# Vision tower of two layers on one core: norms staggered by stream, constant products in TensorE's waits, a padded copy of v moved

## The chip, the cores and the metric

The kernel runs on one core of a Trainium2 chip. The metric is the device time of one execution in microseconds (us), as the median of several runs. The core's engines are TensorE (PE: matmuls and transposes into PSUM banks; PEld is its loading of weights), VectorE (DVE), ScalarE (ACT), GpSimd (POOL) and SyncE (SP, which issues DMAs). Each has its own list of instructions, in the order in which the program writes them, and they wait for one another through semaphores.

## The reference

32 images become 37 tokens each of 256 channels (1184 tokens). Then two layers follow, each an attention block and an expert block, both with a layernorm ahead and added back.

```
h = layernorm(patches(x) @ W + b, cls token first, + pos) * gamma + beta
h = h + rwkv(layernorm(h))       # token shift, lora mix, r k v w, wkv6 scan, layernorm, @ W_o
h = h + moe0(layernorm(h))       # 8 experts, top 2, silu(x w1) w2
h = h + diff_attn(layernorm(h))  # 8 heads of two softmaxes, a0 - lam a1, rms, @ Wout
h = h + moe1(layernorm(h))       # 32 experts, top 6, silu(gate) * up, down, and a shared expert
layernorm(x) = (x - mean) * rsqrt(var + 1e-5)
```

## The kernel before

Channels lie on the partitions in two halves (`KH`), tokens along the free axis. The tokens are cut into four streams of eight images, 296 columns each, and each stream has two PSUM banks of its own, `c.ps[s][:, 0, :]` and `c.ps[s][:, 1, :]`. The program is a row of phases, each built by one function and closed by a barrier of all engines: `phase_tokens` (0 to 126 us of the profiled span), `phase_wkv` (127 to 221), `phase_blocks` (221 to 497, the experts of layer 0 in 26 blocks of 128 rows), `phase_qkv` (498 to 566), `phase_pairs` (567 to 634, the attention of 16 pairs of images) and `phase_tail` (634 to 1044, out projection, norm and the experts of layer 1).

A layernorm runs through three engines for each stream: TensorE multiplies by a constant 1/256 matrix (`norm_mean_pe`, L123, 4 matmuls of 296 columns with the passes of f32), VectorE centres (L146), ScalarE squares (L151), TensorE takes the variance (`norm_var_pe`, L132, in 16 matmuls in the trace that stream one column each), ScalarE takes the root (L156), VectorE forms a diagonal (L161, L164), TensorE spreads it over the partitions (`norm_spread_pe`, L140), and VectorE scales (L170). `in_turn` (L183) writes every stage for all four streams before the next stage. `staggered` (L173) writes step t: each stage with lag l for stream t - l, the greatest lag first. Which of the two is used sets only the order on each engine.

In `phase_tokens` TensorE does the patch embedding (L323), norm `n0`, norm `n1`, `lora` (L341), `mix` (L352) and `project` (L360, L366), all in turn; VectorE's `mix_input` is the scale of `n1`. At the end of the phase `bonus` products (L390) go to VectorE (L514). `phase_wkv` starts with one ScalarE activation that copies the v of the tokens into a padded layout in the unused end of `c.raw_all` (L811, tile `raw<-v`), and TensorE's first transposes, `turn` (L640), wait for it; then come `head_sums` (L693) and VectorE's products (L745, L765, L773, L788, L790, L755). In `phase_blocks` the norm `ny` is in turn; `project_y` (L1083), the residual add (L1212), norm `nx` and the router logits (`tile_logits`, L1099) are staggered. Transposes of the rows (L1107), ranks (L1113, L1117), the inverse of the routing (L1126, after VectorE's chain up to L915), the loop over blocks (L1143, L1153, L1165) and transposes back (L1185, after the last block's rows have returned from DRAM) follow. In `phase_qkv` the norm `nm` and the projections (`project`, L1743, groups 0 to 5) are in turn; ScalarE rounds the normed x to `hi` (L1763) and VectorE takes the rest, `lo` (L1785). `phase_pairs` has its stages (`scores` L1866, `turn` L1875, `weigh_v` L1883) in a sweep of its own. In `phase_tail` VectorE divides by the rms (L1349), `turn_o` (L1451) and `project_o` (L1460) feed a staggered norm `nx`, the logits (L1472), and then the experts (L1491, L1504).

Two lines for the orders:

```
for t in range(STREAMS + max(lag for lag, stage in stages)):          # staggered
    for lag, stage in sorted(stages, key=lambda x: -x[0]):
        if 0 <= t - lag < STREAMS: stage(t - lag)
for lag, stage in stages:                                             # in_turn
    for s in range(STREAMS): stage(s)
```

Of the kernel before, what the change touches and what calls it, by code (L numbers as in the profile page):

```python
# [21 lines left out]
P = 128  # L22
# [83 lines left out]
def wait_alone(c, eng, sem, value):  # L106


    eng.wait_ge(sem, value)
    eng.sem_inc(c.passed, 1)  # L110

# [119 lines left out]
def phase_tokens(nc, c):  # L231
    with ExitStack() as ctx:
# [33 lines left out]
        start_ready, zero_ready = sem("start_ready"), sem("zero_ready")  # L266
        padded, left_step, reach_step, keys_step, keys_done = (
# [9 lines left out]
        with nc.Block() as block:  # L277
# [34 lines left out]
            def _(pe):  # L312
# [43 lines left out]
                def project(f, s):  # L356
# [6 lines left out]
                    else:  # L363
                        for m in range(KH):
# [5 lines left out]
                in_turn([(0, embed)] + norm_stages_pe(pe, c, n0, 1, tokens_of) + norm_stages_pe(pe, c, n1, 4, residual_of) +  # L370
                          [(7, lora), (8, lambda s: mix(0, s)), (9, lambda s: project(0, s))])
# [15 lines left out]
                for s in S2:  # L387
# [3 lines left out]
                    last.then_inc(bonus_mm, 1)  # L391

            @block.vector
            def _(dve):
# [46 lines left out]
                def apply_mix(f, s):  # L441
# [3 lines left out]
                    for k in range(KH):  # L445
# [4 lines left out]
                in_turn([(0, tokens)] + norm_stages_dve(dve, c, n0, 1, tokens_of, residual) +  # L450
                          norm_stages_dve(dve, c, n1, 4, residual_of, mix_input) + [(8, lambda s: apply_mix(0, s))])
# [66 lines left out]
            def _(act):  # L518
# [8 lines left out]
                in_turn(norm_stages_act(act, c, n0, 1) + norm_stages_act(act, c, n1, 4) + [(7, tanh_mix)])  # L527
# [40 lines left out]
def phase_wkv(nc, c):  # L568
# [8 lines left out]
    with ExitStack() as ctx:  # L577
# [18 lines left out]
        v_pad = c.raw_all[:, 2 * RAW - ROWS * BLK:2 * RAW].rearrange("p (r x) -> p r x", x=BLK)  # L596
# [6 lines left out]
        v_copied = sem("v_copied")  # L603
# [21 lines left out]
        with nc.Block() as block:  # L625
            @block.tensor
            def _(pe):
                pe.wait_ge(c.scan_tables_loaded, 16)

                def turn(n):  # L630

                    if n < GROUPS:
                        g, source = n, v_pad
                        pe.wait_ge(v_copied, 1)
# [89 lines left out]
                while done < NP:  # L724
                    head_sums(done)
                    done += 1

# [82 lines left out]
            def _(act):  # L810
                act.activation(v_pad[:, :, :], v[:, :, 0:BLK], ACT.Copy).then_inc(v_copied, 1)  # L811
# [148 lines left out]
def phase_blocks(nc, c, tag, experts):  # L960
# [7 lines left out]
    with ExitStack() as ctx:  # L968
# [46 lines left out]
        with nc.Block() as block:  # L1015
# [56 lines left out]
            def _(pe):  # L1072
# [30 lines left out]
                in_turn(norm_stages_pe(pe, c, ny, 0, y_of))  # L1103
                staggered([(3, project_y)] + norm_stages_pe(pe, c, nx, NX_LAG, residual_of) + [(NX_LAG + 3, tile_logits)])
# [15 lines left out]
                last.then_inc(ranked, 1)  # L1120

# [6 lines left out]
                last.then_inc(inverted, 1)  # L1128
                def invert_gates():
# [166 lines left out]
def phase_tail(nc, c, weights):  # L1296
# [9 lines left out]
    NX_LAG = 3  # L1306
# [840 lines left out]
```

## Time and profile before

| | us |
|---|---|
| runs (3) | 1043.19, 1048.92, 1050.86 |
| median | 1048.92 |
| the profiled execution | 1046.63 |
| its span | 1044.8 |
| TensorE busy in the span | 938.8 (90%) |
| VectorE, ScalarE, GpSimd busy | 540.0, 276.9, 280.8 |
| mean granted clock of TensorE | 0.911 |

The span is that of the one profiled execution; 1.8 us of its time lie around the span. In the page's slices a digit 9 is 90% or more of full speed, so a 5 is half. The busy time of TensorE is modelled, and a busy engine need not be one at its peak.

### The profile page before, as it was taken

Reading aid. Unit: us, or ns where it says so; the run is one execution under the profiler, and the core shown is the slowest. Engines: PE = TensorE matmul, PEld = TensorE weight load, DVE = VectorE, ACT = ScalarE, POOL = GpSimd, SP = SyncE. Lnnn points to the kernel's source line nnn. Section 1 sums busy time; section 2 is a strip of 40 time slices with the busy share of each in tenths; the row PEclk is TensorE's granted clock in tenths of the full one; section 3 lists DMA queues with packets and bytes.
Section 4 is the critical chain, followed back from the end, with each engine's and each line's share of the span. In section 5 each row is a group of like instructions: output and inputs, shape, how many; then the busy total and the mean of one; then the engine's idle time right before and its main releaser. Section 6 shows DMA issues by size and latency. Waiting matters only on the chain. (4 is left out here: it accounts for less than half of the span.)

```text
span 1044.8 us, 20427 instructions
## 1 busy us (share of the span) xinstructions
PE 938.8 (90%) x8471; PEld 837.1 (80%) x8471; DVE 540.0 (52%) x912; ACT 276.9 (27%) x474; POOL 280.8 (27%) x198
## 2 busy tenths in 40 slices
PE   8989896679499999996896886999999999999997
PEld 6856564467389999995784886888999999999997
DVE  1657799256620211101401896256666766776764
ACT  0322230021112111110334773222222232222221
POOL 0026300000135544532000776132222422322320
PEclk9888998568599999998798896989899999999999
DMA  8000000000589999983000001102233233233211
GB/s 293 2 1 0 1 3 4 4 28 1 196 334 322 321 340 315 339 279 70 2 1 1 3 1 61 61 1 100 77 107 123 77 110 119 83 111 112 77 47 47
DMA packets 22790, 108.98 MB, mean 104 GB/s; under 512 B 4645, under 2 KB 12517, under 8 KB 17221
## 3 DMA queue, kind: packets, MB, share of 16 engines
q0 software_dynamic: 8736, 61.35, 17.1%
q1 hardware_dynamic: 13988, 46.69, 13.1%
q8 instruction: 50, 0.82, 0.3%
q14 instruction: 16, 0.12, 0.0%
HBM read 100.50 MB, written 7.52 MB: 103 GB/s over the span
## 5 line engine op out<-in xcount | busy, mean ns | idle before, releaser
L1491 PE MATMUL tail_ps<-hi,wqkv_hi 128*128 128x392 f32 (+1 forms) x408 | 107.8, 346 | 0.0
L1491 PE MATMUL tail_ps<-hi,wqkv_lo 128*128 128x392 f32 (+1 forms) x408 | 107.4, 345 | 0.0
L1491 PE MATMUL tail_ps<-lo,wqkv_hi 128*128 128x392 f32 (+1 forms) x408 | 107.2, 344 | 0.0
L1153 PE MATMUL moe_ps<-moe_xt,moe_wt_area 128*128 128x128 f32 x832 | 98.8, 278 | 0.0
L1153 PEld LDWEIGHTS moe_ps<-moe_xt,moe_wt_area 128*128 128x128 f32 x832 | 96.7, 195 | 0.1
L1242 DVE TENSOR_SCALAR moe_yb<-moe_ps,row_gates 128x256 f32<-128x256 f32 x26 | 12.6, 484 | 160.7 <-PE moe_ps L1165 160.7
L1165 PE MATMUL moe_ps<-moe_wt_area,moe_hid 128*128 128x256 f32 x416 | 93.9, 380 | 0.0
L1625 DVE TENSOR_TENSOR tail_hlo<-tail_oT,tail_hhi 128x784 fp32r<-128x784 f32 (+1 forms) x51 | 66.9, 1311 | 47.6 <-ACT tail_hhi L1563 47.6
L1414 POOL CAST wqkv_hi<-raw 128x1536 fp32r<-128x1536 f32 x17 | 27.1, 1594 | 226.6 <-PE tail_ps L1504 226.6
L1165 PEld LDWEIGHTS moe_ps<-moe_wt_area,moe_hid 128*128 128x128 f32 x416 | 77.3, 191 | 9.3
L1563 ACT ACTIVATE tail_hhi<-tail_oT 128x784 fp32r<-128x784 f32 (+1 forms) x51 | 44.1, 865 | 131.6 <-DVE tail_oT L1637 126.3
L1633 DVE TENSOR_TENSOR tail_oT<-tail_ps,tail_oT 128x392 f32<-128x392 f32 (+1 forms) x96 | 54.0, 563 | 47.8 <-PE tail_ps L1491 47.8
L1561 ACT ACTIVATE tail_oT<-tail_ps 128x392 f32<-128x392 f32 (+1 forms) x102 | 50.5, 497 | 104.9 <-PE tail_ps L1491 104.8
L1491 PEld LDWEIGHTS tail_ps<-hi,wqkv_hi 128*128 128x128 f32 x408 | 76.2, 191 | 0.2 <-POOL lo L1427 0.2
L1491 PEld LDWEIGHTS tail_ps<-hi,wqkv_lo 128*128 128x128 f32 x408 | 76.0, 191 | 0.0
L1491 PEld LDWEIGHTS tail_ps<-lo,wqkv_hi 128*128 128x128 f32 x408 | 75.7, 190 | 0.0
L1416 POOL TENSOR_TENSOR wqkv_lo<-raw,wqkv_hi 128x1536 fp32r<-128x1536 f32 x17 | 71.0, 4175 | 1.4
L1292 ACT ACTIVATE moe_hid<-moe_ps 128x512 f32<-128x512 f32 x52 | 30.9, 597 | 148.1 <-PE moe_ps L1153 148.1
L1037 POOL DMA_INDIRECT moe_wt_area<-in_blocks,weight_rows x26 | 25.7, 989 | 154.5 <-DVE weight_rows L894 146.9
L1050 POOL DMA_INDIRECT sums<-moe_yb,add_rows x26 | 41.7, 1605 | 67.3 <-DMA sums<-moe_yb,add_rows 60.0
L1504 PE MATMUL tail_ps<-tail_hhi,wqkv_hi 128*128 128x392 f32 (+1 forms) x204 | 54.3, 348 | 6.0 <-DVE h L1644 6.0
L1504 PE MATMUL tail_ps<-tail_hlo,wqkv_hi 128*128 128x392 f32 (+1 forms) x204 | 53.9, 346 | 0.0
(329 smaller groups left out, 1684.1 us busy)
## 6 DMA issues: line engine op xcount, KB each, us to landing
raw<-in_moe SPq DMA_DIRECT2D x17, 768.0 KB, 4.2
tail_stream_area<-gate_rows SPq DMA_DIRECT2D x8, 1184.0 KB, 5.6
y<-gate_rows SPq DMA_DIRECT2D x8, 1184.0 KB, 5.7
x_rows<-raw SPq DMA_DIRECT2D x5, 256.0 KB, 2.2
moe_wt_area<-sums SPq DMA_DIRECT2D x5, 256.0 KB, 4.0
raw<-in_wqkv SPq DMA_DIRECT2D x1, 1024.0 KB, 5.3
r<-in_patches SPq DMA_DIRECT2D x2, 432.0 KB, 4.5
k<-in_patches SPq DMA_DIRECT2D x1, 864.0 KB, 5.9
```

What stands on the lines that cost most here:

```text
L1050: pool.indirect_dma_start(c.sums[:, :], bass.IndirectOffsetOnAxis(ap=c.add_rows[:, b:b + 1], axis=0), yb[b % YB][:, :], None, compute_op=A ...
L1153: last = pe.matmul(pu[b % 2][j // 4][:, j % 4, :], up_at(wt[b % WB], k, j), xt[b % 2][:, k, :], start=(k == 0), stop=(k == KH - 1))
L1165: last = pe.matmul(pd[b % 2][:, 0:C], hid[b % 2][:, j, :], down_at(wt[b % WB], j), start=(j == 0), stop=(j == UP - 1))
L1292: act.activation(hid[b % 2][:, 4 * q:4 * q + 4, :], pu[b % 2][q][:, :, :], ACT.Silu).then_inc(hid_ready, 1)
L1414: pool.tensor_copy(whi[b], raw[b][:, 0:WIDTH]).then_inc(w_hi, 1)
L1416: pool.tensor_tensor(wlo[b], raw[b][:, 0:WIDTH], whi[b].bitcast(F32), ALU.subtract).then_inc(w_split, 1)
L1491: last = pe.matmul(pu[j][:, 0:w], up_at(wt[b], k, j), xt[:, k, at], start=(n == 0), stop=(n == 5))
L1504: last = pe.matmul(pd[:, m, 0:w], down_at(wt[b], j, m), xt[q][:, j, 0:w], start=(n == 0), stop=(n == 3 * DOWN - 1))
L1561: act.activation(act_out[q][:, j, 0:w], pu[2 * j][:, 0:w], ACT.Silu).then_inc(act_done, 1)
L1563: act.activation(hhi[q][:, :, 0:w], hid[q][:, :, 0:w], ACT.Copy).then_inc(hi_ready, 1)
L1625: dve.tensor_tensor(hlo[q][:, :, 0:w], hid[q][:, :, 0:w], hhi[q][:, :, 0:w].bitcast(F32), ALU.subtract).then_inc(hid_split, 1)
L1633: dve.tensor_tensor(act_out[q][:, a, 0:w], pu[2 * a + 1][:, 0:w], act_out[q][:, a, 0:w], ALU.mult).then_inc(multiplied, 1)
```

## The change

A helper `keep_warm` is new, with a constant bf16 tile `c.warm` of ones (GpSimd sets it at the start): it issues so many matmuls of 256 columns into a PSUM bank that nothing reads then. It is called in `phase_tokens` (3 after each variance of `n1`, 3 after each `lora`, 14 at the end), in `phase_wkv` (20 at the end), in `phase_blocks` (3 after each variance of `ny`, 4 after the logits of streams 1 to 3, 72 after the ranks, 30 after the inverse, 80 after the last block), in `phase_qkv` (3 after each variance), in `phase_pairs` (32 at the start, 12 after each of the first four `scores`, 16 at the end) and in `phase_tail` (46 at the start, 4 after the logits of streams 1 to 3). Before the 14, the 72 and the last 16 it waits for `bonus_done`, `rows_done` and `topped`. Norm `n0` is staggered with the embedding, `ny` with `project_y` and `nx` in one list, and the norm of `phase_qkv` with group 0 of the projections at lag 4. The padded copy of v moves to ScalarE's list in `phase_tokens`, after v has been evacuated, and ScalarE waits for it at the phase's end.

```diff
+def keep_warm(pe, c, bank, times):
+    rows = bank.shape[0]
+    for i in range(times):
+        pe.matmul(bank[:, 0:2 * P], c.warm[:, 0:rows], c.warm[:, :], start=True, stop=True)
...  phase_tokens, tensor
-                in_turn([(0, embed)] + norm_stages_pe(pe, c, n0, 1, tokens_of) + norm_stages_pe(pe, c, n1, 4, residual_of) +
-                          [(7, lora), (8, lambda s: mix(0, s)), (9, lambda s: project(0, s))])
+                def filled(stage, half=1):
+                    def both(s):
+                        stage(s)
+                        keep_warm(pe, c, c.ps[s][:, half, :], 3)
+                    return both
+                staggered([(0, embed)] + norm_stages_pe(pe, c, n0, 1, tokens_of))
+                pe.wait_ge(warm_ready, 1)
+                mean, var, spread = (stage for lag, stage in norm_stages_pe(pe, c, n1, 4, residual_of))
+                in_turn([(4, mean), (5, filled(var)), (6, spread), (7, filled(lora)), (8, lambda s: mix(0, s)), (9, lambda s: project(0, s))])
...
+                pe.wait_ge(bonus_done, 1)
+                keep_warm(pe, c, c.ps[0][:, 0, :], 14)
...  vector and scalar: n0 staggered, n1 in turn, as above
...  scalar, in the loop that evacuates
+                        if (f, s) == (3, 1):
+                            act.wait_ge(evacuated, 3 * STREAMS)
+                            act.activation(c.v_pad[:, :, :], by_row(c.v)[:, :, 0:BLK], ACT.Copy).then_inc(v_copied, 1)
+                act.wait_ge(v_copied, 1)
...  gpsimd
+                pool.memset(c.warm[:, :], 1.0).then_inc(warm_ready, 1)
...  phase_wkv
-                        g, source = n, v_pad
-                        pe.wait_ge(v_copied, 1)
+                        g, source = n, c.v_pad
...
+                keep_warm(pe, c, pq[:, 3, :], 20)
...
-                act.activation(v_pad[:, :, :], v[:, :, 0:BLK], ACT.Copy).then_inc(v_copied, 1)
...  phase_blocks, tensor
-                in_turn(norm_stages_pe(pe, c, ny, 0, y_of))
-                staggered([(3, project_y)] + norm_stages_pe(pe, c, nx, NX_LAG, residual_of) + [(NX_LAG + 3, tile_logits)])
+                def var_filled(s):
+                    var(s)
+                    keep_warm(pe, c, c.ps[s][:, 1, :], 3)
+                def logits_filled(s):
+                    tile_logits(s)
+                    if s:
+                        keep_warm(pe, c, c.ps[1][:, 1, :], 4)
+                staggered([(0, mean), (1, var_filled), (2, spread), (3, project_y)] +
+                          norm_stages_pe(pe, c, nx, NX_LAG, residual_of) + [(NX_LAG + 3, logits_filled)])
...
                 last.then_inc(ranked, 1)
+                pe.wait_ge(rows_done, 1)
+                keep_warm(pe, c, c.ps[0][:, 0, :], 72)
...
                 last.then_inc(inverted, 1)
+                keep_warm(pe, c, c.ps[0][:, 0, :], 30)
...  after the loop over blocks
+                keep_warm(pe, c, c.ps[2][:, 0, :], 80)
...  vector and scalar: ny and nx in one staggered list
...  phase_tail, tensor
+                keep_warm(pe, c, c.ps[3][:, 1, :], 46)
                 staggered([(0, lambda s: turn_o(0, s)), (1, lambda s: turn_o(1, s)), (2, project_o)] +
-                          norm_stages_pe(pe, c, nx, NX_LAG, residual_of) + [(NX_LAG + 3, logits)])
+                          norm_stages_pe(pe, c, nx, NX_LAG, residual_of) + [(NX_LAG + 3, logits_filled)])
...  phase_qkv, tensor
-                in_turn(norm_stages_pe(pe, c, nm, 0, residual_of) + [(3 + g, stage(g)) for g in range(GROUPS)])
+                staggered([(0, mean), (1, var_filled), (2, spread), (4, stage(0))])
+                in_turn([(4 + g, stage(g)) for g in range(1, GROUPS)])
...  scalar: round_x at lag 2 and group 0 at lag 4 staggered; vector: left_of_x at lag 3
...  phase_pairs, tensor
+                def scores_filled(t, b):
+                    scores(t, b)
+                    if isinstance(t, int) and t < 4:
+                        keep_warm(pe, c, o_ps[1], 12)
+                keep_warm(pe, c, o_ps[1], 32)
-                sweep(pe, [(1, scores), (4, turn), (5, weigh_v)])
+                sweep(pe, [(1, scores_filled), (4, turn), (5, weigh_v)])
+                pe.wait_ge(topped, PAIRS + 1)
+                keep_warm(pe, c, score[:, 0, :], 16)
```

## Rows read from the trace of the kernel before

**Rows 1.** The page's slices: the granted clock of TensorE, in tenths.

```profile
PEclk9888998568599999998798896989899999999999
```

**Rows 2.** Stretches of 2 us: sum, PE, PEld, DVE, ACT, POOL busy, PEclk, DMA.

```profile
230.00:232.00 2.00, 2.00 (x24) 2.00 (x24) 0.17 (x1) 1.88 (x4) 0.00 (x0) 0.71 0.04 8
...
250.00:252.00 2.00, 2.00 (x21) 1.76 (x20) 1.45 (x2) 0.26 (x1) 0.00 (x0) 1.00 0.00 0
...
262.00:264.00 2.00, 1.62 (x5) 0.77 (x4) 0.51 (x2) 0.77 (x1) 0.00 (x0) 0.50 0.00 0
...
270.00:272.00 2.00, 2.00 (x12) 1.94 (x10) 1.93 (x26) 1.49 (x3) 0.00 (x0) 0.55 0.66 224
...
690.00:692.00 2.00, 1.24 (x19) 1.13 (x17) 1.48 (x2) 1.54 (x2) 1.85 (x2) 0.91 0.00 0
```

**Rows 3.** Timeline of TensorE, first phase: start, duration, engine, line, tiles, [idle <-releaser].

```profile
24.53 5.98 PE L323 MATMUL tk_ps<-y,wtok 128*128 128x288 f32 x24
...
34.47 4.42 PE L132 MATMUL tk_ps<-mean_w,tk_sq 128*74 128x1 f32 x64
...
41.96 6.40 PE L123 MATMUL tk_ps<-h,mean_w 128*128 128x296 f32 x16
```

**Rows 4.** Timeline of VectorE around the first two phases.

```profile
53.49 0.76 DVE L170 TENSOR_TENSOR tk_xn<-key_area,tk_ps 128x592 f32<-128x592 f32 x1
...
125.63 0.78 DVE L514 TENSOR_TENSOR y<-tk_ps,v 128x592 f32<-128x592 f32 x1 [0.22 <-PE tk_ps L390]
...
134.65 0.53 DVE L745 TENSOR_TENSOR wkv_q<-r,k 128x352 f32<-128x352 f32 x1 [1.10 <-PE wkv_pa L693]
...
219.09 1.38 DVE L773 TENSOR_TENSOR y<-wkv_z,y 128x96 f32<-128x96 f32 x2
```

**Rows 5.** Timeline of ScalarE at the start of phase_wkv.

```profile
127.46 1.97 ACT L811 ACTIVATE raw<-v 128x2048 f32<-128x2048 f32 x1 [5.16 <-PEq L2032]
```

**Rows 6.** Timeline of TensorE in phase_blocks.

```profile
221.51 7.14 PE L123 MATMUL moe_ps<-y,mean_w 128*128 128x296 f32 x16 [3.71 <-PEq L2032]
...
228.49 6.07 PE L132 MATMUL moe_ps<-mean_w,moe_wt_area 128*74 128x1 f32 x64
...
264.49 3.58 PE L1099 MATMUL moe_ps<-router,moe_wt_area 128*128 128x8 f32 x16 [0.86 <-DVE moe_wt_area L170]
...
267.92 4.25 PE L1107 MATMUL moe_ps<-ident_p,moe_wt_area 128*128 128x128 f32 x20
...
282.36 1.16 PE L1126 MATMUL moe_ps<-moe_ids,moe_at_row 128*128 128x52 bf16 x20 [9.20 <-DVE moe_ids L915]
...
297.23 0.44 PE L1143 MATMUL moe_ps<-ident_p,moe_xb 128*128 128x128 f32 x2 [1.39 <-DMA moe_xb<-x_rows,take_rows]
...
491.87 4.91 PE L1185 MATMUL moe_ps<-ident_p,moe_wt_area 128*128 128x128 f32 x20 [9.99 <-DMA moe_wt_area<-sums]
```

**Rows 7.** Timeline of TensorE in phase_qkv.

```profile
498.21 4.22 PE L123 MATMUL qkv_ps<-h,mean_w 128*128 128x296 f32 x16 [1.43 <-PEq L2032]
...
511.57 0.86 PE L1743 MATMUL qkv_ps<-hi,wqkv_hi 128*128 128x296 f32 x2 [1.55 <-DVE lo L1785]
```

**Rows 8.** Timeline of VectorE in phase_qkv.

```profile
499.48 0.77 DVE L146 TENSOR_TENSOR pair_area<-h,qkv_ps 128x592 f32<-128x592 f32 x1 [2.44 <-PE qkv_ps L123]
```

**Rows 9.** Timeline of ScalarE in phase_qkv.

```profile
500.29 0.70 ACT L151 ACTIVATE pair_area<-pair_area 128x592 f32<-128x592 f32 x1 [24.68 <-DVE pair_area L146]
```

**Rows 10.** Timeline of TensorE at the start of phase_pairs.

```profile
568.02 1.20 PE L1866 MATMUL pr_score<-raw 32*64 32x37 f32 x64 [5.26 <-ACT raw L1901]
```

**Rows 11.** Timeline of VectorE at the start of phase_tail.

```profile
637.75 11.38 DVE L1349 TENSOR_TENSOR pair_area<-pair_area,o_ms 74x2048 f32<-74x2048 f32 x3
```

**Rows 12.** Chain of waits in phase_tail: start, duration, engine, tile, line, count.

```profile
644.60 7.11 PE tail_ps L1451 x32
...
660.50 1.04 PE tail_ps L123 x4
...
744.93 4.32 PE tail_ps L1491 x24
```

More of the change, by code:

```diff
@@ L448, in apply_mix @@
                     last.then_inc(mix_applied, 1)
-                in_turn([(0, tokens)] + norm_stages_dve(dve, c, n0, 1, tokens_of, residual) +
-                          norm_stages_dve(dve, c, n1, 4, residual_of, mix_input) + [(8, lambda s: apply_mix(0, s))])
+                staggered([(0, tokens)] + norm_stages_dve(dve, c, n0, 1, tokens_of, residual))
+                in_turn(norm_stages_dve(dve, c, n1, 4, residual_of, mix_input) + [(8, lambda s: apply_mix(0, s))])
                 def leave(p):
@@ L525, in tanh_mix @@
                     act.activation(tanh_m[s][:, :], c.ps[s][:, 0, 0:CH], ACT.Tanh).then_inc(tanh_ready, 1)
-                in_turn(norm_stages_act(act, c, n0, 1) + norm_stages_act(act, c, n1, 4) + [(7, tanh_mix)])
+                staggered(norm_stages_act(act, c, n0, 1))
+                in_turn(norm_stages_act(act, c, n1, 4) + [(7, tanh_mix)])
                 for s in S2:
@@ L1101, in tile_logits @@
                     last.then_inc(logits_ready, 1)
-                in_turn(norm_stages_pe(pe, c, ny, 0, y_of))
-                staggered([(3, project_y)] + norm_stages_pe(pe, c, nx, NX_LAG, residual_of) + [(NX_LAG + 3, tile_logits)])
+                mean, var, spread = (stage for lag, stage in norm_stages_pe(pe, c, ny, 0, y_of))
+                def var_filled(s):
[7 more added lines that the diff above has]
+                          norm_stages_pe(pe, c, nx, NX_LAG, residual_of) + [(NX_LAG + 3, logits_filled)])
                 for t in range(RT):
@@ L1216, in residual_of @@
                     return c.h[:, :, at[s]]
-                in_turn(norm_stages_dve(dve, c, ny, 0, y_of, affine))
-                staggered([(NX_LAG - 1, add)] +
+                staggered(norm_stages_dve(dve, c, ny, 0, y_of, affine) + [(NX_LAG - 1, add)] +
                           norm_stages_dve(dve, c, nx, NX_LAG, residual_of,
@@ L1265, in _ @@
             def _(act):
-                in_turn(norm_stages_act(act, c, ny, 0))
-                staggered(norm_stages_act(act, c, nx, NX_LAG))
+                staggered(norm_stages_act(act, c, ny, 0) + norm_stages_act(act, c, nx, NX_LAG))
                 act.wait_ge(exp_in, 1)
@@ L1474, in logits, with logits_filled @@
                     last.then_inc(logits_ready, 1)
+                def logits_filled(s):
+                    logits(s)
+                    if s:
+                        keep_warm(pe, c, c.ps[1][:, 1, :], 4)
+                keep_warm(pe, c, c.ps[3][:, 1, :], 46)
                 staggered([(0, lambda s: turn_o(0, s)), (1, lambda s: turn_o(1, s)), (2, project_o)] +
-                          norm_stages_pe(pe, c, nx, NX_LAG, residual_of) + [(NX_LAG + 3, logits)])
+                          norm_stages_pe(pe, c, nx, NX_LAG, residual_of) + [(NX_LAG + 3, logits_filled)])
                 def go_up(i, b, ch):
@@ L1755, in stage, with var_filled @@
                     return lambda s: project(g, s)
-                in_turn(norm_stages_pe(pe, c, nm, 0, residual_of) + [(3 + g, stage(g)) for g in range(GROUPS)])
+                mean, var, spread = (stage for lag, stage in norm_stages_pe(pe, c, nm, 0, residual_of))
+                def var_filled(s):
+                    var(s)
+                    keep_warm(pe, c, c.ps[s][:, 1, :], 3)
+                staggered([(0, mean), (1, var_filled), (2, spread), (4, stage(0))])
+                in_turn([(4 + g, stage(g)) for g in range(1, GROUPS)])
             @block.scalar
@@ L1775, in stage @@
                     return lambda s: take(g, s)
-                in_turn(norm_stages_act(act, c, nm, 0) + [(2, round_x)] + [(3 + g, stage(g)) for g in range(GROUPS)])
+                staggered(norm_stages_act(act, c, nm, 0) + [(2, round_x), (4, stage(0))])
+                in_turn([(4 + g, stage(g)) for g in range(1, GROUPS)])
                 act.wait_ge(lam_ready, 1)
@@ L1786, in left_of_x @@
                                       ALU.subtract).then_inc(lo_done, 1)
-                in_turn(norm_stages_dve(dve, c, nm, 0, lambda s: c.h[:, :, at[s]],
-                                        lambda s: norm_scale_dve(dve, c, nm, s, n[s], xn[s][:, :, :])) + [(2, left_of_x)])
+                staggered(norm_stages_dve(dve, c, nm, 0, lambda s: c.h[:, :, at[s]],
+                                          lambda s: norm_scale_dve(dve, c, nm, s, n[s], xn[s][:, :, :])) + [(3, left_of_x)])
                 dve.wait_ge(c.attn_loaded, ATTN_LOADS * 16)
@@ L1998, in tower @@
         c.ident_c = sb("ident_c", [GT, GT])
+        c.warm = sb("warm", [P, 2 * P], BF16)
         c.raw_all = sb("raw", [P, 2 * RAW])
```

4 lines of the change are left out of this document (2 added, 2 removed).

## The prediction

> **What bounds the kernel now.** I read the page first, then the granted clock by stretch, then each phase's timeline on the engine that ends it. TensorE is busy 90% of the span, and most of the span is block products that run at full clock: in the slices the dips below 9 lie at slices 4 and 6 to 8 (the norms and scan), 20, 22 to 24 (norm, qkv, pairs) [rows 1]. No product that carries the expert phases is touched. So the change can only work on the edges of phases and on TensorE's clock around them. The granted clock has two levels, 2.4 GHz (1.00) and 1.2 GHz (0.50). It falls where TensorE has long queues of one-column variance matmuls or thin spreads although its modelled busy time is 2.00 of 2 us: within 230 to 232 us (0.71), among variances; it stays at 1.00 where a staggered norm has the 296-column `project_y` in every step (250 to 252), and is at 0.50 at 262 to 264, once no such product is left in the steps; the same fall is at 690 to 692 in the tail [rows 2]. What a fall costs: four means take 4.22 us at full clock [rows 7] and 6.40 in a stretch mostly at half [rows 3]; four variances 4.42 [rows 3] against 6.07 [rows 6]. I price half clock as twice the duration of a TensorE item.
>
> Two facts decide the edits. A staggered norm is a chain, since the centring of stream s+1 stands in VectorE's list behind the diagonal of stream s, and the mean of s+1 behind the variance of s. One step costs mean 1.27 (498.21 to 499.48), centring 0.81 (to 500.29), squaring 0.76, variance 4.42/4 = 1.10 [rows 3, 7 to 9], and 0.36 for three constant products: 4.3 us. The pitch of a constant product: 24 products of 392 to 400 columns took 4.32 us [rows 12], 0.18 each, so 256 columns are 0.12, and 0.22 at half clock (an estimate from that row; below, 0.058 by the 20 bf16 products of 1.16 us [rows 6], which have 52 columns, as the lower end; above, 0.25, the pitch of the embedding's 24 in 5.98 us [rows 3]). In a step of 4.3 us TensorE thus streams for 1.05 + 0.36 and a spread, and the rest is variance or waiting. I expect the clock to fall in most of the staggered norms, not in all; for each I work out both ends, kept and lost, and take two thirds of the way to lost, since the rows with a norm alone [rows 2] are nearer to that.
>
> **phase_tokens.** Before, TensorE runs the embedding without a gap until 30.35 (24.53 + 5.98) [rows 3]. Staggered, the first norm's means and variances, and the waits between them, stand ahead of embed(3): steps 1 to 3 add 1.26 + 1.04, 0.2 + 1.03 + 1.04 and 0.6 + 1.03 + 1.04, some 7.2 us. The norm has the embeddings to hide behind, but its last stream only begins at 37.6, and its chain of mean to scale ends about 47.3, where before it was about 46.1: 1.2 late. Four times three constant products follow the variances of `n1`, all ahead of the first spread: 1.4. With 0.36 after lora(0) and 0.3 back for a kept clock, the kept end is +2.7; at half clock the products cost 1.3 more and two means and a variance about 1.5: +5.5. VectorE's first scale (53.49) [rows 4] should so start at 56 to 58.7. I take +4.6. The copy of v stands behind an evacuation and hides behind projections (ScalarE is 27% busy), 0; uncovered it is 1.97 [rows 5]. GpSimd's memset hides behind loads of patches. The 14 products at the end wait for the last bonus result and take 1.7 us from 125.6 on; VectorE ends 126.41 (125.63 + 0.78) [rows 4]: +0.8.
>
> **phase_wkv.** VectorE sets the pace of the first half, and its one gap, 1.10 us at 134.65, comes from the copy by way of `turn` and `head_sums` [rows 4, 5]: -1.1. The whole 1.97 can't be had, since VectorE had other work meanwhile. The 20 products end before VectorE's 220.47 (219.09 + 1.38) [rows 4], 0. With the 0.8 above: -0.3 for the pair.
>
> **phase_blocks.** With `ny` and `nx` in one list at full clock the logits come some 6.5 us earlier than at 268.1 (264.49 + 3.58) [rows 6]: means and variances of 7.14 + 6.07 us [rows 6], at half clock for much of it, now lie beside each other's waits. With the inverse at full clock (-0.5) and the transposes back (-0.5) the kept end is -7.5. Lost in the first steps, before any `project_y`, it gives back 4.4, at the end 1.9 more, and 0.5 elsewhere: -0.7. I take -3.0. The 72 constant products last 8.6 us and the wait they fill is 9.20, ending 282.36 [rows 6]: 0 with little to spare. The 30 lie ahead of a loop that waits for gathered rows (297.23 <- DMA) [rows 6], 0. The 80 take 9.6 of a gap of 9.99 [rows 6], 0. Fills that last longer than their wait are the second rival.
>
> **phase_qkv.** In turn, the norm was no chain: project began at 511.57 [rows 7]. Staggered, the last mean starts at 498.2 + 3 x 4.3 = 511.1, project(0,0) at about 512.2, and two spreads, a variance and fills (2.7 us) come between projections. Kept, that is +0.6 + 2.7 less 2.3 for projections that ran at half clock before (the product of 0.86 us [rows 7]): +1. Lost, three steps cost 2.4 more each, less what the first still has at full clock: +7. I take +5.
>
> **phase_pairs.** TensorE is idle 5.26 us ahead of 568.02 and the clock is low by then [rows 10]. 32 constant products start with the phase, about 566.9; some 20 at 0.22 and 12 at 0.12 are 5.8 us, so the first scores start at 572.8, 4.8 late. Nothing hides this. The first turns at full clock give back 1.1: +3.7, the second-largest term (ends: 32 x 0.058 = 1.9, no more than +0.8; 32 x 0.25 = 8.0, +5.9). The 16 at the end finish with VectorE: +0.1, in the same sum.
>
> **phase_tail.** VectorE's rms division ends 649.13 (637.75 + 11.38) [rows 11]; until then TensorE's transposes need not hurry. 46 products (5.5 us) fill the time before the first transposes. Before, 32 transposes took 7.11 us at half clock and the first mean started at 660.50 [rows 12]. Kept at full clock the mean comes at 653.9 (after 649.13, 16 transposes 1.8 and projections 3), -6.6, and the norm's end gains 1.8; logits' fills cost 0.4: -8. The transposes are of 74 rows, though, and variances come between: lost again at about 645, -3.3 and -0.8 and +0.3, -3.8. I take -5.2. The experts follow at full clock either way.
>
> **Sum.** 4.6 - 0.3 - 3.0 + 5.0 + 3.7 - 5.2 = +4.8 us. The profiled execution took 1046.63 (span 1044.8 and 1.8 around it), 2.3 under the median of the runs, 1048.92. 1046.63 + 4.8 = 1051.4. Its own range, between all kept and all lost with 3 more for spread of runs, is 1040 to 1060.
>
> **A rule weighed.** The clock rose within 270 to 272 us (0.55 there) [rows 2], after TensorE had run nothing but the 20 transposes of L1107 from 267.92 on [rows 6]. By the Trainium skill (TensorE: Matmul & The Clock Gate, Part 4: PE-mode transpose) transposes don't count as busy for the clock. By that rule the 72 products would begin at half clock.
>
> **Rivals.** (1) The constant products hold the clock at full in every staggered norm. For it: 250 to 252 at 1.00 [rows 2] with a norm in every step. Against: those steps hold 2.2 us of projections, twice what mean and fills hold per step. All kept ends: 2.7 - 0.3 - 7.5 + 1.0 + 3.7 - 8.0 = -8.4, 1038.2. (2) Slower: the products after the ranks outlast their wait. Place: the 72, with VectorE's chain through L915 to 282.36 as cover [rows 6]; from about 5 of them at half clock (72 x 0.12 + 5 x 0.10 = 9.1) TensorE is late for the inverse, and the gather of rows, which the block loop waits for, is late with it; all at half clock are 15.8, 6.6 late. With the clock lost in every norm (+11.4: 5.5 - 0.3 - 0.7 + 7.0 + 3.7 - 3.8) that is +18.0, 1064.6. For it: full clock at 272 came only just before [rows 2], and earlier logits shift that. (3) The clock doesn't rise before the 72 as it did at 271.8, because transposes alone now stand before them. As a mechanism of this kernel: some 27 start at half clock, 27 x 0.22 + 45 x 0.12 = 11.3 against 9.1, +2.2: 1053.6. The rule above says this; the row at 270 to 272 [rows 2] speaks against it. (4) The copy's removal gains nothing since later waits take its place: +1.1, inside the forecast's range.
>
> **Chances.** The forecast has 0.50, rival 1 0.25, rival 2 0.15, rival 3 with 4 0.10. A measurement tells about 1% from no change (10.5 us: under 1038.4 or over 1059.4). Faster: more than half of rival 1, and 0.08 of the forecast, 0.24. Slower: rival 2 and 0.06 of the forecast, 0.21. The same: 0.55. The range is 1036 to 1063: it holds the forecast, most of rival 1, rival 3, and the lower part of rival 2.
>
> **What would show it.** Right: the first `tk_xn` scale of VectorE at 56 to 59 us; VectorE's 1.10 us gap in phase_wkv gone; granted clock at 0.50 somewhere in each of the staggered norms; the first product of project in phase_qkv 14 to 20 us after the first mean, where it was 13.4; the first scores 5.9 us after the phase's start (1.1 before); the first mean of the tail some 21 to 23 us into its phase (26 before). Wrong: clock 1.00 through the norms (then rival 1), a gap ahead of L1126 that is gone with the inverse late (rival 2), or 32 products in phase_pairs much shorter than 5.8 us, which would take up to 3 us off.

## Result and profile after

The changed kernel takes 1057.32 us as the median of 20 runs (1048.29 to 1070.34), the kernel before 1048.09 in 20 runs beside it: ratio 1.0089, 95% interval 1.0062 to 1.0116, slower by 9.3 us with an interval of 6.5 to 12.2. The forecast was +4.8 us, 1051.4 in a range of 1036 to 1063. The 1051.4 was counted from the profiled execution of 1046.63; from the median of 1048.09 the same +4.8 is 1052.9.

The profiled execution took 1070.34 us, the longest of the 20 and 13 over their median, so its 23.7 us over the execution profiled before aren't the change's cost. The page's slices of the granted clock, after:

```profile
PEclk9886998668899999999699999789899999999999
```

Beside [rows 1], slice 11 (the end of phase_blocks' head) reads 8 for 5, slices 22, 23 and 25 read 9 for 8, 8 and 6, but slice 4 (80 to 107 us, the mixing loop) reads 6 for 8, slice 20 reads 6 for 7 and slice 26 reads 7 for 9. The mean granted clock is 0.924 against 0.911, and the kernel is slower. A higher clock where nothing waits for TensorE gains no time.

The timeline of TensorE in phase_tokens (start, duration, engine, line, tiles, count), and VectorE's first scale:

```profile
31.71 5.98 PE L334 MATMUL tk_ps<-y,wtok 128*128 128x288 f32 x24
...
37.53 0.66 PE L149 MATMUL tk_ps<-tk_diag,mean_w 74*128 74x296 f32 x2
...
46.19 5.75 PE L132 MATMUL tk_ps<-h,mean_w 128*128 128x296 f32 x16
...
52.81 0.49 PE L119 MATMUL tk_ps<-warm 128*128 128x256 bf16 x3
...
62.05 2.31 PE L352 MATMUL tk_ps<-xf,w_lora 128*128 128x296 f32 x4
```

```profile
59.25 0.77 DVE L179 TENSOR_TENSOR tk_xn<-key_area,tk_ps 128x592 f32<-128x592 f32 x1 [0.69 <-PE tk_ps L149]
```

The embedding of the last stream starts at 31.71 where it was 24.53, and ends at 37.69 where it was 30.5 [rows 3]; 4 variances now have three products of `c.warm` each between them, and the first scale comes at 59.25, 5.8 us after 53.49 [rows 4].

TensorE in phase_qkv, the steps of the staggered norm:

```profile
510.55 1.23 PE L132 MATMUL qkv_ps<-h,mean_w 128*128 128x296 f32 x4 [1.54 <-PEq L2094]
513.38 1.98 PE L141 MATMUL qkv_ps<-mean_w,pair_area 128*74 128x1 f32 x16 [1.59 <-ACT pair_area L160]
515.22 0.80 PE L119 MATMUL qkv_ps<-warm 128*128 128x256 bf16 x3
515.82 2.18 PE L132 MATMUL qkv_ps<-h,mean_w 128*128 128x296 f32 x4
...
522.23 2.18 PE L132 MATMUL qkv_ps<-h,mean_w 128*128 128x296 f32 x4
...
528.64 2.18 PE L132 MATMUL qkv_ps<-h,mean_w 128*128 128x296 f32 x4
530.19 0.90 PE L1788 MATMUL qkv_ps<-hi,wqkv_hi 128*128 128x296 f32 x2
```

The same in stretches of 2 us (sum, then PE, PEld, DVE, ACT, POOL busy, clock, DMA share, GB/s):

```profile
514.00:516.00 2.00, 2.00 (x15) 1.88 (x16) 0.28 (x2) 0.88 (x2) 0.00 (x0) 0.50 0.00 0
...
522.00:524.00 2.00, 2.00 (x7) 1.51 (x5) 0.64 (x2) 0.07 (x1) 0.00 (x0) 0.50 0.00 0
...
528.00:530.00 2.00, 2.00 (x8) 1.53 (x8) 0.64 (x2) 0.26 (x1) 0.00 (x0) 0.50 0.00 0
```

From the second mean on a step is 6.4 us (the first is 5.3) and not 4.3, since mean (2.18), variance (2.19) and the products (0.80) run at half clock from 513.6 on. The four means that took 4.22 us in turn [rows 7] now span 18.1 + 2.2, and the first projection starts 19.6 us after the first mean, where it was 13.4.

TensorE in phase_blocks and at the start of phase_pairs and phase_tail:

```profile
281.00 4.28 PE L1143 MATMUL moe_ps<-ident_p,moe_wt_area 128*128 128x128 f32 x20
...
285.58 8.03 PE L119 MATMUL moe_ps<-warm 128*128 128x256 bf16 x72
294.84 0.79 PE L1164 MATMUL moe_ps<-moe_ids,moe_at_row 128*128 128x52 bf16 x20 [1.22 <-DVE moe_ids L940]
...
495.52 8.90 PE L119 MATMUL moe_ps<-warm 128*128 128x256 bf16 x80
504.42 1.37 PE L1226 MATMUL moe_ps<-ident_p,moe_wt_area 128*128 128x128 f32 x8
...
586.61 6.35 PE L119 MATMUL pr_o<-warm 128*74 128x256 bf16 x32 [4.13 <-PEq L2094]
592.89 0.87 PE L1919 MATMUL pr_score<-raw 32*64 32x37 f32 x64
...
657.68 5.18 PE L119 MATMUL tail_ps<-warm 128*128 128x256 bf16 x46 [0.90 <-PEq L2094]
663.29 2.01 PE L1490 MATMUL tail_ps<-ident_f,pair_area 74*128 74x74 f32 x16 [0.42 <-DVE pair_area L1388]
...
672.40 6.71 PE L1499 MATMUL tail_ps<-tail_oT,w_out 128*128 128x296 f32 x16
678.95 3.69 PE L1490 MATMUL tail_ps<-ident_f,pair_area 74*128 74x74 f32 x32
682.48 1.21 PE L132 MATMUL tail_ps<-h,mean_w 128*128 128x296 f32 x4
```

The 72 take 8.03 us, 0.11 each, and 1.22 us of waiting are left before the inverse, which went from 1.16 [rows 6] to 0.79: they cost nothing. The 80 after the last block take 8.90 in a wait that was 9.99 [rows 6]. The 32 take 6.35 us at mostly half clock, and the scores follow without a wait: 6.3 us after the phase's first product, which is what held them up. At the tail's start 46 take 5.18.

The phases of all profiled executions, in us, worked out from the timelines: each number is the distance between the ends of the last instructions of two phases. "To experts" is from the end of phase_pairs to the first product of `in_moe` weights in the tail; "experts" runs from there to the start of the last down product. One execution each, so differences of 2 or 3 us in a cell mean little by themselves.

| kernel | tokens | wkv | blocks | qkv | pairs | to experts | experts |
|---|---|---|---|---|---|---|---|
| before | 126.5 | 94.1 | 276.7 | 68.6 | 67.8 | 63.1 | 342.8 |
| changed | 141.6 | 88.9 | 279.2 | 76.0 | 71.3 | 64.4 | 341.9 |
| e1 stagger alone | 139.7 | 91.8 | 278.2 | 76.7 | 67.3 | 67.0 | 337.6 |
| e2 products alone | 130.8 | 93.2 | 275.6 | 69.7 | 71.9 | 62.0 | 337.4 |
| e3 copy alone | 126.8 | 92.6 | 274.6 | 68.6 | 67.9 | 63.1 | 336.8 |
| e4 without the 32 | 135.1 | 91.4 | 275.2 | 73.2 | 67.7 | 61.4 | 337.1 |
| e5 tokens in turn | 132.4 | 89.7 | 273.6 | 74.3 | 71.4 | 64.4 | 341.9 |
| e6 qkv in turn | 143.7 | 88.2 | 277.2 | 69.8 | 70.7 | 62.0 | 336.7 |
| e7 products after the mean | 134.9 | 88.7 | 271.9 | 69.9 | 72.1 | 64.2 | 337.0 |
| e8 reduced | 129.5 | 93.6 | 275.1 | 71.5 | 68.1 | 61.4 | 336.0 |
| e9 n0 staggered only | 140.0 | 92.7 | 276.9 | 68.6 | 67.9 | 63.1 | 342.7 |
| e10 reduced, no 46 | 126.3 | 92.5 | 282.0 | 71.3 | 67.8 | 61.7 | 340.2 |
| e11 combined | 126.8 | 92.9 | 274.6 | 69.8 | 67.8 | 62.0 | 335.9 |
| e12 combined, qkv too | 126.1 | 92.8 | 271.4 | 70.0 | 67.7 | 61.4 | 341.9 |

### The profile page after: what moved, and what is told of

Read it like the earlier page. It is cut to its first block and busy times, and to the rows that moved or that the text cites. A ratio compares the mean times of both kernels' runs of the same rounds, so it can differ in the third digit from the quotient of the medians.

```text
span 1068.5 us, 21284 instructions
## 1 busy us (share of the span) xinstructions
PE 996.1 (93%) x8901; PEld 879.3 (82%) x8901; DVE 540.6 (51%) x912; ACT 277.2 (26%) x474; POOL 279.5 (26%) x199
## 5 line engine op out<-in xcount | busy, mean ns | idle before, releaser
L1608 ACT ACTIVATE tail_hhi<-tail_oT 128x784 fp32r<-128x784 f32 (+1 forms) x51 | 44.1, 865 | 131.6 <-DVE tail_oT L1682 126.3
L1062 POOL DMA_INDIRECT moe_wt_area<-in_blocks,weight_rows x26 | 25.6, 986 | 151.9 <-DMA x_rows<-raw 144.3
```

Of the source, the lines that this page charges most:

```text
L1608: act.activation(hhi[q][:, :, 0:w], hid[q][:, :, 0:w], ACT.Copy).then_inc(hi_ready, 1)
```

## Experiments

Theory A is the forecast's: the staggered norms are chains, longer than the norms in turn and mostly at half clock, and the constant products at the start of phase_pairs are uncovered. Theory B blames the constant products for all of it. Ratios are to the kernel before, with 95% intervals.

**e1, staggering alone.**

```diff
-    for i in range(times):
+    for i in range(0):            # in keep_warm
```

> The changed kernel without any of its constant products (the three norms staggered and the copy of v moved stay). Theory A, the staggered norms are chains that end later and run at half clock: phase_qkv some 6 us longer than before (its last mean 18 us after the first), phase_tokens 3 to 4 longer, phase_wkv 1 shorter, phase_blocks within 3 of before, pairs and tail as before; together 4 to 8 us slower than before. Theory B, the constant products are what costs and the staggering gains: no slower than before, 0 to 6 us faster.

Measured: 1060.87 us, ratio 1.0103 (1.0060 to 1.0146), +10.8 us. Theory B falls: without one constant product the kernel isn't faster but as slow as the changed one, or slower. It is more than A said (4 to 8): phase_qkv's last mean came 17.9 us after the first, as expected, but phase_tokens was 139.7 and not 130. e9 takes that up.

**e2, constant products alone.**

```diff
-                staggered([(0, embed)] + norm_stages_pe(pe, c, n0, 1, tokens_of))
+                in_turn([(0, embed)] + norm_stages_pe(pe, c, n0, 1, tokens_of))
...
-                staggered([(0, mean), (1, var_filled), (2, spread), (4, stage(0))])
+                in_turn([(0, mean), (1, var_filled), (2, spread), (4, stage(0))])
```

(and the same for ny, and for VectorE's and ScalarE's lists)

> The changed kernel with the norms of phase_tokens, phase_blocks (ny) and phase_qkv in turn as before; all constant products and the moved copy stay. Theory A: tokens +2.5 (12 + 3 products ahead of waiting engines, 14 at the end), qkv +1, pairs +4, tail 4 to 6 shorter, blocks within 2, wkv -1: 0 to 4 us slower than before, and 5 to 9 faster than the changed kernel. Theory B: 9 us or more slower than before, no faster than the changed kernel.

Measured: 1048.34, ratio 0.9998 (0.9967 to 1.0029). The products' gains and costs cancel. So the 9 us between this kernel and the changed one stand with the staggering.

**e3, the copy of v alone.** The edits of e1 and e2 together:

```diff
-    for i in range(times):
+    for i in range(0):
...
-                staggered([(0, embed)] + norm_stages_pe(pe, c, n0, 1, tokens_of))
+                in_turn([(0, embed)] + norm_stages_pe(pe, c, n0, 1, tokens_of))
```

> Only the copy of v moved, no constant products, all norms in turn as before. Theory A: the 1.10 us gap of VectorE at the start of phase_wkv is gone and the phase, and the run, are 1 us shorter (within the noise of the runs; the phase table shows it). Rival: a later wait takes its place, phase_wkv as long as before (93.0 us).

Measured: 1047.91, ratio 1.0005 (0.9968 to 1.0042), no difference that can be measured; the phase is 92.6 against 94.1. VectorE's timeline in this kernel, where [rows 4] has the gap:

```profile
131.57 2.21 DVE L781 TENSOR_TENSOR wkv_carried<-r,w 128x960 f32<-128x960 f32 x2
133.71 0.51 DVE L771 TENSOR_TENSOR wkv_q<-r,k 128x352 f32<-128x352 f32 x1
134.14 0.51 DVE L791 TENSOR_TENSOR wkv_z<-wkv_pa,v 128x352 f32<-128x352 f32 x1
```

No idle time stands behind L781 now: the 1.10 us are gone, and no later wait took their place.

**e4, without the 32 at the start of phase_pairs.**

```diff
-                keep_warm(pe, c, o_ps[1], 32)
                 sweep(pe, [(1, scores_filled), (4, turn), (5, weigh_v)])
```

> The changed kernel without the 32 constant products at the start of phase_pairs. Theory A: they stand ahead of the first scores uncovered, so phase_pairs is 3 to 4 us shorter than in the changed kernel (71.5 there, 68.1 before) and the run 3 to 4 us faster than the changed kernel, 5 to 6 us slower than before. Rival: without them the scores of the first steps run at half clock and the time comes back, run and phase as in the changed kernel.

Measured: 1052.74, ratio 1.0051 (1.0021 to 1.0080), 4.6 us below the changed kernel by the medians; phase_pairs 67.7. The rival falls: the scores of the first two steps ran at half clock (1.20 us, as in [rows 10]) and nothing came back.

**e5 and e6, one norm each back in turn.**

```diff
-                staggered([(0, embed)] + norm_stages_pe(pe, c, n0, 1, tokens_of))      # e5
+                in_turn([(0, embed)] + norm_stages_pe(pe, c, n0, 1, tokens_of))
...
-                staggered([(0, mean), (1, var_filled), (2, spread), (4, stage(0))])    # e6
+                in_turn([(0, mean), (1, var_filled), (2, spread), (4, stage(0))])
```

> The changed kernel with norm n0 of phase_tokens in turn as before; all else as changed. Theory A: the embedding, which TensorE bounds, ends near 30.5 us and not at 37.7, the first lora product comes at 57.9 and not at 62, and the phase is 131 us long (in the changed kernel 135 to 141); 4 to 8 us faster than the changed kernel, 1 to 5 slower than before. Theory B (the phase's length comes from its constant products): 139 us, as in the changed kernel.

Measured: 1054.16, ratio 1.0055 (1.0019 to 1.0090), 3.2 us below the changed kernel, where 4 to 8 were expected; the embedding ended at 31.1, the first lora product came at 61.15 and not 57.9. TensorE's list up to there is that of e2, where it came at 57.94; the clock was at half from 37.2 to 47.5 and from 54.3 to 64.5 us here and from 39.5 to 46.3 and from 53.1 to 59.9 in e2. The phase took 132.4.

> The changed kernel with the norm of phase_qkv in turn as before. Theory A: phase_qkv 69 to 70 us (73 to 76 staggered, 68.6 before), the run 4 to 7 us faster than the changed kernel, 2 to 5 slower than before. Theory B: phase_qkv stays at 73 or more.

Measured: 1055.74, ratio 1.0077 (1.0038 to 1.0117). The phase did what A said, 69.8; the run fell by only 1.6, where 4 to 7 were expected. The intervals are 3 to 4 us to each side, so this run alone doesn't size the term.

**e7, the chain without the half clock.**

```diff
-                def var_filled(s):
-                    var(s)
-                    keep_warm(pe, c, c.ps[s][:, 1, :], 3)
+                def mean_filled(s):
+                    mean(s)
+                    keep_warm(pe, c, c.ps[s][:, 1, :], 12)
-                staggered([(0, mean), (1, var_filled), (2, spread), (4, stage(0))])
+                staggered([(0, mean_filled), (1, var), (2, spread), (4, stage(0))])
```

(and the same for ny in phase_blocks)

> The changed kernel, with 12 constant products after each mean of phase_qkv and of ny in phase_blocks, where TensorE waits 1.6 us for centring and squaring, in place of the 3 after each variance. It tells the chain apart from the clock. Theory A (chain at full clock costs 1 us, half clock the other 5 to 7): the clock stays full in these norms, each step is 4.0 us, the last mean of phase_qkv starts 12 us after the first, phase_qkv is 69 to 70.5 us, phase_blocks 271 to 274; the run 6 to 10 us faster than the changed kernel. Rival (the chain itself is what costs, or the products hold TensorE up): phase_qkv stays at 73 to 76 us whatever the clock.

Measured: 1048.79, ratio 1.0006 (0.9975 to 1.0036), 8.5 us below the changed kernel. TensorE's timeline of this kernel, first step, and the stretches:

```profile
496.43 1.24 PE L132 MATMUL qkv_ps<-h,mean_w 128*128 128x296 f32 x4 [1.54 <-PEq L2094]
497.50 1.47 PE L119 MATMUL qkv_ps<-warm 128*128 128x256 bf16 x12
499.26 1.23 PE L141 MATMUL qkv_ps<-mean_w,pair_area 128*74 128x1 f32 x16 [0.28 <-ACT pair_area L160]
500.35 1.24 PE L132 MATMUL qkv_ps<-h,mean_w 128*128 128x296 f32 x4
```

```profile
502.00:504.00 2.00, 2.00 (x23) 1.69 (x21) 0.96 (x2) 0.70 (x1) 0.00 (x0) 1.00 0.00 0
...
508.00:510.00 2.00, 2.00 (x18) 1.61 (x17) 1.05 (x4) 0.85 (x2) 0.00 (x0) 1.00 0.03 8
```

Twelve products (1.47 us) stand in the wait for centring and squaring and leave 0.28 of it. The step is 3.92 us, the last mean starts 11.9 us after the first, the clock is 1.00 throughout, and phase_qkv is 69.9. So the price of the staggered norm in phase_qkv was the half clock (73.2 to 76.0 us with it, and 76.7 in e1 without any product); the chain itself costs 1.3 (69.9 against 68.6).

**e8, reduced.** The edits of e2 and e4, and in phase_tokens:

```diff
-                in_turn([(4, mean), (5, filled(var)), (6, spread), (7, filled(lora)), ...
+                in_turn([(4, mean), (5, var), (6, spread), (7, lora), ...
...
-                pe.wait_ge(bonus_done, 1)
-                keep_warm(pe, c, c.ps[0][:, 0, :], 14)
```

> All norms in turn, no 32 constant products in phase_pairs, none in phase_tokens; the moved copy and the other products stay (after the ranks, the inverse, the blocks, the variances of ny and nm, the scores, at the start of the tail, at the ends of wkv and pairs). Theory A: phase_tokens 126.5, wkv 93, pairs 67.7, tail 3 to 5 shorter up to its first expert product: 4 to 7 us faster than before. Rival (the tail's time varies on its own, constant products at phase ends bring nothing): same as before within 2 us.

Measured: 1042.41, ratio 0.9961 (0.9922 to 1.0000), 5.4 us below its kernel before by the medians. The interval only just reaches no change. The tail's part to the first expert product gains 1.7 of the 3 to 5 expected. Phase_tokens (129.5) and phase_qkv (71.5) are longer than before in this profile, and its largest gain is 6.8 us in the experts' part, which the edit doesn't touch; the last section takes that up.

**e9, n0 staggered in the kernel before.**

```diff
-                in_turn([(0, embed)] + norm_stages_pe(pe, c, n0, 1, tokens_of) + norm_stages_pe(pe, c, n1, 4, residual_of) +
+                staggered([(0, embed)] + norm_stages_pe(pe, c, n0, 1, tokens_of))
+                in_turn(norm_stages_pe(pe, c, n1, 4, residual_of) +
```

> The kernel before with the one edit that norm n0 is staggered with the embedding. Theory A (the forecast's term: steps of the norm stand ahead of the last embedding): embedding ends at 37.7 and not 30.5, first lora 4 to 5 us late, and the run 4 to 5 us slower than before. Theory C (the profiles so far: later start of the mixing loop also moves it against the clock's falls, and it runs at half clock for 24 us in two of four): phase_tokens 134 to 141 where it was 126.5, run 8 to 14 us slower than before. Theory B (no cost by itself): as before.

Measured: 1051.01, ratio 1.0037 (0.9996 to 1.0078), +3.9 us: A's size, though its interval still includes no change. Its profiled execution (1058.87) was one of C's: the mixing loop at half clock. TensorE in that loop, in this kernel and in e4, where the clock had come back at 94.7:

```profile
94.11 4.32 PE L366 MATMUL tk_ps<-xf,w_rkv 128*128 128x296 f32 x8
98.35 2.34 PE L352 MATMUL tk_ps<-tanh_m,w_lora 32*128 32x296 f32 x4
100.62 4.32 PE L366 MATMUL tk_ps<-xf,w_rkv 128*128 128x296 f32 x8
```

```profile
98.29 1.26 PE L363 MATMUL tk_ps<-tanh_m,w_lora 32*128 32x296 f32 x4
99.48 2.26 PE L377 MATMUL tk_ps<-xf,w_rkv 128*128 128x296 f32 x8
101.67 1.26 PE L363 MATMUL tk_ps<-tanh_m,w_lora 32*128 32x296 f32 x4
```

A round of the loop is 6.5 us at half clock and 3.4 at full, and TensorE is the bound in both. From lora to the bonus products it is 73.4 to 75.2 us in four of the six profiled executions with n0 staggered (changed, e1, e6, e9), 67.0 in e4 and e7, and 65.0 to 67.0 in those with n0 in turn. The median of e9 (+3.9) is too small for every execution to pay it.

**e10, e8 without the 46 in the tail.**

```diff
-                keep_warm(pe, c, c.ps[3][:, 1, :], 46)
```

> The reduced kernel (all norms in turn, none of the 32, none in phase_tokens) without the 46 constant products at the start of phase_tail. If the forecast's tail term is right they are worth 3 to 8 us: 1046 to 1050 against 1042.4. If the profiles of the tail are (from the phase's start to the first expert product 61.4 to 64.4 us with them, 63.1 without): 0 to 2 us slower than the reduced kernel.

Measured: 1045.94, ratio 0.9976 (0.9940 to 1.0012); 3.5 us over e8 by the medians, 1.6 by the ratios. It lies between the two expectations and settles neither.

**e11 and e12, combined.** e11 is e8 with ny staggered and e7's twelve products after each mean of ny; e12 has the norm of phase_qkv as e7 has it, too.

```diff
-                in_turn([(0, mean), (1, var_filled), (2, spread)])        # e11 and e12, ny
-                staggered([(3, project_y)] + norm_stages_pe(pe, c, nx, NX_LAG, residual_of) + ...
+                staggered([(0, mean_filled), (1, var), (2, spread), (3, project_y)] +
+                          norm_stages_pe(pe, c, nx, NX_LAG, residual_of) + ...
...
-                in_turn([(0, mean), (1, var_filled), (2, spread), (4, stage(0))])      # e12
+                staggered([(0, mean_filled), (1, var), (2, spread), (4, stage(0))])
```

> The reduced kernel with ny staggered in phase_blocks and 12 constant products after each of its means. Theory A: phase_blocks 272 us against 275, the run 2 to 4 us faster than the reduced kernel, 1038 to 1041. Rival: the time is given back, since the loop over blocks waits for its weights: as the reduced kernel.

> As the combined kernel, and the norm of phase_qkv staggered as well, with 12 constant products after each mean. Theory A: phase_qkv 69.9 us, where in turn it is 69.7 to 71.5: the same as the combined kernel within 2 us. Rival (staggering at full clock gains there): 3 us faster or more.

Measured: e11 1040.22, ratio 0.9939 (0.9907 to 0.9971); e12 1039.47, ratio 0.9932 (0.9900 to 0.9964). Both are faster than the kernel before, e12 by 7.1 us (3.8 to 10.5), and 17.8 below the changed kernel by the medians, 16.4 by the ratios. Between e8, e11 and e12 the intervals overlap. The router's logits end 43.4 to 43.6 us after the first mean of phase_blocks in e11 and e12 and 46.7 in e8, which is the 3 us that A expected; but e3, with `ny` in turn and no constant product, has 43.4 too, so single profiles don't show that the staggering gains them.

## Why the prediction held, and where it missed

The direction was right and the time fell into the range, but the +4.8 lies below the measured 6.5 to 12.2, and the range held partly by luck: terms that were wrong by 3 to 4 us each had opposite signs, as the items show.

- **phase_tokens, +4.6.** The step "stand ahead of embed(3)" was right to 0.1 us (37.6 forecast, 37.69; 24.53 + 5.98 is 30.51 and not 30.35, which makes it 37.7), and the one edit by itself measures +3.9 (e9). The first scale came at 59.25, past the forecast's 58.7. The constant products there were under-sized: 2.6 us counted, 4.3 by e2's phase (130.8 against 126.5). The step that failed is that nothing behind the first scale was asked: a later start meets the clock elsewhere, and in four of six profiles the mixing loop ran at half clock, some 8 us.
- **The copy and phase_wkv, -0.3.** The gap of 1.10 us is gone, the 14 products end at 141.44, 0.7 after VectorE's last result (139.95 + 0.78). Rival 4 falls by e3, where no later wait took the gap's place. In the changed kernel the phase is 5 us shorter, though, 88.2 to 91.4 in all with n0 staggered and constant products, 92.5 to 94.1 in the others but e1 (91.8) and e5 (89.7). The falls of the clock lie elsewhere in it, but TensorE is at half clock for 34.1 us of it in the changed kernel and also in e8, where the phase takes 93.6, so their sum doesn't explain it. Not foreseen, and the cause stays open.
- **phase_blocks, -3.0.** Mis-sized: 273.6 to 279.2 in the four profiles with ny staggered as in the change, 274.6 to 276.9 in before, e2, e3, e8 and e9 with it in turn (e10 has 282.0). The gain was about zero, near the "lost" end of -0.7. The step that failed is "the logits come some 6.5 us earlier": they end 48.9 us after the phase's first mean where it was 46.6, and TensorE is at half clock for 22.7 us of that stretch in both kernels. With the products after the means (e7, e11, e12) the half clock is down to 5.6 to 6.7 us, the logits end at 43.4 to 43.9, and the phase takes 271.9, 274.6 and 271.4: a "kept" end, but at -2 to -5 and not -7.5. In the profiles with `ny` in turn the logits end anywhere from 43.4 (e3) to 48.8 (e10), so part of this may be chance.
- **phase_qkv, +5.** Measured +4.6 to +7.4 in three profiles (and +8.1 in e1 without products); both ends that the forecast worked out are there, the lost one at +7.4 and the kept one (e7) at +1.3, where +1 was forecast.
- **phase_pairs, +3.7.** 3.5 by the phase, 4.6 by e4's median. 32 products took 6.35 us where 5.8 was forecast, at 0.11 and 0.2 each.
- **phase_tail, -5.2.** The largest miss. From the phase's start to the first expert product the nine profiles with the 46 have 61.4 to 64.4 (mean 62.6), the five without 61.7 to 67.0 (mean 63.6): -1.0, and e10 gives 1.6 to 3.5. The step that failed is the first mean at 653.9, "after 649.13, 16 transposes 1.8 and projections 3": 4.8 us behind VectorE's division by the rms. In the changed kernel the division ends at 672.33 (660.95 + 11.38) and the mean starts at 682.48, 10.1 us behind it. Before, TensorE had between the two:

```profile
651.50 5.48 PE L1460 MATMUL tail_ps<-tail_oT,w_out 128*128 128x296 f32 x16
656.81 3.69 PE L1451 MATMUL tail_ps<-ident_f,pair_area 74*128 74x74 f32 x32
```

The 46 let the projections start 0.1 us behind the division (672.40) where it was 2.4 (651.50). But they took 6.6 us and not 3, as the clock was at half from 667.2 to 677.5 us, and 32 more transposes (3.5 us), which the forecast left out, stand ahead of the mean in both kernels. So the mean comes 25.6 us after the end of phase_pairs where it was 26.7, and 24.6 to 25.6 in all nine profiles with the 46. In the changed kernel the clock falls again in the norm that follows, at 691 and 718 us.

- **The rivals.** Rival 3 falls: the 72 ran at 0.11 from their start (8.03 us). The granted clock was 0.50 from 276 to 284 us and rose at about 284.9 (worked out from the 0.77), while the 20 transposes ran (281.00 to 285.28) and ahead of the 11 rank products and the 72:

```profile
284.00:286.00 2.00, 2.00 (x22) 1.91 (x21) 1.21 (x13) 1.68 (x4) 0.00 (x0) 0.77 0.95 313
```

In the kernel before it also rose while they ran (0.55 in 270 to 272) [rows 2]. By the Trainium skill (TensorE: Matmul & The Clock Gate, Part 4: PE-mode transpose) the 72 would have started at half clock; the measurement decides against that for these f32 transposes. Router products, and four constant products in the changed kernel, ran right ahead of the transposes, so that transposes alone raise the clock isn't shown. Rival 2 falls too: 1.22 us of the wait were left. Rival 1 falls by the rows of phase_qkv above.
- **Readings.** Two readings of the forecast don't hold as written, and neither moves its sum: the page's clock is below 9 also in slices 2, 3, 9 to 11, 19, 25, 27 and 29, and reads 9 in slices 6 and 24; the squaring takes 0.70 [rows 9] and not 0.76.

The terms as measured are about +7 for phase_tokens (3.9 by e9 and 3 of products and clock), -4 wkv, 0 blocks, +6 qkv, +4 pairs, -1 tail: +12, at the upper end of the run's 6.5 to 12.2. The forecast's +4.8 was low since it gave the tail 4 us and the blocks 3 too much gain and phase_tokens 2 too little cost, and phase_wkv's 4 us made up for part of it. Most of these sizes come from one execution each, so the sum is a rough one and doesn't confirm the terms one by one.

## What to carry to other kernels

Staggering a norm gained nothing here that the runs can tell from noise, not even beside the embedding (e9: +3.9) or `project_y`. Where a norm has nothing beside it, the chain of each stream leaves TensorE waiting and at half clock (phase_qkv), and even at full clock in turn is as fast (e11 and e12). If constant products are to hold the clock, put them in the wait itself (here after the mean, 12 of them) and not behind an item on the path, and count each one that no wait covers at its full price. Before sizing such a gain, follow the clock through the next stage, not only to where the products end.

## What the runs showed that I hadn't expected

**The order of two instructions goes with 5 us.** In all 14 profiled executions the experts' part of the tail takes either 335.9 to 337.6 us or 340.2 to 342.8. VectorE's first gate multiplication and GpSimd's cast of the next weights start 0.01 to 0.21 us apart in ten of them, 1.4 to 1.5 in the other four. VectorE (first fence) and GpSimd (second) in e11, then both in e12:

```profile
722.05 0.99 DVE L1680 TENSOR_TENSOR tail_oT<-tail_stream_area,tail_oT 128x800 f32<-128x800 f32 x1 [1.70 <-DMA tail_stream_area<-gate_rows]
723.98 1.24 DVE L1668 TENSOR_TENSOR tail_hlo<-tail_oT,tail_hhi 128x800 fp32r<-128x800 f32 x1 [0.94 <-ACT tail_hhi L1606]
```

```profile
722.09 2.29 POOL L1451 CAST wqkv_hi<-raw 128x1536 fp32r<-128x1536 f32 x1 [28.51 <-PE tail_ps L1547]
724.46 4.14 POOL L1453 TENSOR_TENSOR wqkv_lo<-raw,wqkv_hi 128x1536 fp32r<-128x1536 f32 x1
```

```profile
717.76 2.25 DVE L1680 TENSOR_TENSOR tail_oT<-tail_stream_area,tail_oT 128x800 f32<-128x800 f32 x1 [1.81 <-DMA tail_stream_area<-gate_rows]
720.95 3.23 DVE L1668 TENSOR_TENSOR tail_hlo<-tail_oT,tail_hhi 128x800 fp32r<-128x800 f32 x1 [0.94 <-ACT tail_hhi L1606]
```

```profile
717.69 1.48 POOL L1451 CAST wqkv_hi<-raw 128x1536 fp32r<-128x1536 f32 x1 [28.50 <-PE tail_ps L1547]
719.24 4.09 POOL L1453 TENSOR_TENSOR wqkv_lo<-raw,wqkv_hi 128x1536 fp32r<-128x1536 f32 x1
```

Where VectorE starts first (by 0.01 to 1.5 us, eight profiles) its 800-column product takes 0.99 us; where GpSimd does (by 0.01 to 0.21 us, six profiles: before, changed, e5, e9, e10, e12) it takes 2.1 to 2.3, and the next one 3.2 instead of 1.2 to 1.9, and TensorE waits 3.5 us for the result (until 725.21 in e12). All fourteen fall that way. In five of these six the clock then stands at half for 3.4 (e12) or 6.8 us; in e10 it doesn't fall, and its experts' part is the shortest of the six, 340.2. The Trainium skill says why such a pair can stall each other: by SBUF — State Buffer, section SBUF: two separate sides, the two engines share a pair of ports as an exclusive lock, and of a VectorE operation with two SBUF inputs and a GpSimd operation that reads SBUF the first to start holds it to its end. The durations here fit that to the number: the cast ends at 719.17 in e12 and VectorE's product 0.84 later, the subtraction behind it ends at 723.33 and VectorE's next operation 0.85 later, and so in all six. In the other eight VectorE's second operation starts while the cast is running and ends 0.84 to 0.85 after it (e11: 725.22, the cast 724.38). No run here moved one of the two by itself, so the cause is argued from their order and these ends, not shown by an edit. It puts a step of some 5 us into the comparison of any two executions, beside the falls of the clock; the runs of the kernel before spread over 16 us (1039.83 to 1055.56).

**The clock's falls move with any shift ahead of them.** The mixing loop started 5 us later in the six profiles with n0 staggered, and took 2 us or 8 to 10 us more than in the kernel before, by where the fall came. A phase that nothing in the change touches can so gain or lose more than the edit is worth.
